# Norms, router logits and the second node table of a two-layer graph network follow tile by tile inside the stages that make their rows

## What was changed

A class `TileNorm` holds the steps of the norm by tile, with the variance, the root and the rows made in two halves of five tiles; three stages call it. `edge_sums` runs elu with the norm, the transposes and the logits of layer 0 behind it, adds its elu in fewer VectorE operations (ScalarE makes the part below zero), and sends 26 scatters; X + XN is added in the first node table's stage instead. The gather of the expert products moves out of `sparse_experts` and behind the test for overfull experts: for layer 0 into `collect_and_tabulate`, with the second norm and node table by tile, for layer 1 into `collect_and_store`, with the store by pairs of tiles. `conv_nodes` makes the transposes of the next tile while ScalarE works on this one, and takes in the third norm and the router of layer 1. The scatters are shared out anew: 26 in the edge sums, 8 and 84 in the experts (before 10 in the norm, 18 and 96), 16 in the node table (10 and 16 in norm and table), 186 in the attention (170).

```diff
+
+HALVES = ((0, NT // 2), (NT // 2, NT))
+
+
+class TileNorm:
...
+        self.o = Order(dve, self.measured)
+
+    def statistics(self, t):
+        self.o.mark(self.nc.vector.bn_stats(self.stats[:, t], self.m.X[:, t]))
+
+    def variance(self, k):
+        lo, hi = HALVES[k]
+        self.o.settle()
+        for t in range(lo, hi):
+            self.o.mark(self.nc.vector.bn_aggr(self.mv[:, t], self.stats[:, t]))
+        self.o.settle()
+        self.nc.vector.tensor_scalar(self.rstd[:, lo:hi], self.mv[:, lo:hi, 1], 1e-5, None, ALU.add).then_inc(self.var_made, 1)
+
+    def rows(self, dve, k):
+        lo, hi = HALVES[k]
+        dve.wait_ge(self.std_made, k + 1)
+        self.o.link(self.nc.vector.reciprocal(self.rstd[:, lo:hi], self.rstd[:, lo:hi]))
+        for t in range(lo, hi):
+            self.nc.vector.tensor_scalar(self.m.XN[:, t], self.m.X[:, t], self.mv[:, t, 0:1], self.rstd[:, t:t + 1],
+                                         ALU.subtract, ALU.mult).then_inc(self.normed, 1)
+
+    def root(self, act, k):
+        lo, hi = HALVES[k]
+        act.wait_ge(self.var_made, k + 1)
+        self.nc.scalar.activation(self.rstd[:, lo:hi], self.rstd[:, lo:hi], ACT.Sqrt).then_inc(self.std_made, 1)
+
+    def turn(self, pe, t):
+        pe.wait_ge(self.normed, t + 1)
+        if t >= 2:
+            pe.wait_ge(self.kept, t - 1)
+        for c in range(KC):
+            last = self.nc.tensor.transpose(self.turned_p[t % 2][:, c * P:c * P + TR], self.m.XN[:, t, self.src_cols(c)],
+                                            self.m.ident[0:TR, 0:TR])
+        last.then_inc(self.turned, 1)
+
+    def keep(self, act, t):
+        act.wait_ge(self.turned, t + 1)
+        self.nc.scalar.copy(self.m.XT[:, :, t * TR:(t + 1) * TR],
+                            self.turned_p[t % 2][:].rearrange("p (c n) -> p c n", c=KC)[:, :, 0:TR]).then_inc(self.kept, 1)
+
+    def logits(self, pe, t, log_p, br=None):
+
+        m, out = self.m, log_p[0:TR, t * N_EXP:(t + 1) * N_EXP]
+        pe.wait_ge(self.kept, t + 1)
+        for k in range(KC):
+            last = self.nc.tensor.matmul(out, m.XT[:, k, t * TR:(t + 1) * TR], m.Wr[:, k], start=(k == 0),
+                                         stop=(k == KC - 1 and br is None), skip_group_check=True)
+        if br is not None:
+            last = self.nc.tensor.matmul(out, m.ones[0:1, 0:TR], br, start=False, stop=True, skip_group_check=True)
+        return last
 
...
+                    o.mark(nc.vector.tensor_tensor(m.X[:, t], m.X[:, t], m.XN[:, t], ALU.add))
+                o.settle()
...
+                pool.wait_ge(attrs_kept, n_chunks)
+                pool.wait_ge(rows1_made, 2)
+                side(pool)
...
+                norm.begin(dve)
+                den = acc[:, :, D:W]
+                o.link(nc.vector.tensor_scalar(den, den, 1e-16, None, ALU.max))
+                o.link(nc.vector.reciprocal(den, den))
                 dve.wait_ge(bias_done, 1)
-                for t in range(NT):
+
+                def divide(t):
                     x = acc[:, t, 0:D]
                     o.link(nc.vector.tensor_tensor(x.rearrange("p (h d) -> p h d", h=H), x.rearrange("p (h d) -> p h d", h=H),
                                                    mid(acc[:, t, D:W], 2, HD), ALU.mult))
-                    o.link(nc.vector.tensor_tensor(x, x, bias_p[0:TR, :], ALU.add))
-                    if t >= 2:
-                        o.settle()
-                    nc.vector.tensor_scalar(g1[:, t % 2], x, 0.0, None, ALU.min).then_inc(pre, 1)
-                    o.mark(nc.vector.tensor_scalar(x, x, 0.0, -1.0, ALU.max, ALU.add))
-                    o.mark(nc.vector.tensor_tensor(m.X[:, t], m.X[:, t], m.XN[:, t], ALU.add))
+                    nc.vector.tensor_tensor(x, x, bias_p[0:TR, :], ALU.add).then_inc(pre, 1)
+                    dve.wait_ge(pre, t + 1)
+                    o.mark(nc.vector.scalar_tensor_tensor(out=m.X[:, t], in0=x, scalar=0.0, in1=m.X[:, t], op0=ALU.max,
+                                                          op1=ALU.add))
+
+                def fold(t):
                     o.settle()
-                    dve.wait_ge(expd, t + 1)
-                    o.link(nc.vector.tensor_tensor(x, x, g1[:, t % 2], ALU.add))
-                    o.link(nc.vector.tensor_tensor(m.X[:, t], m.X[:, t], x, ALU.add))
+                    dve.wait_ge(expd, 2 * t + 2)
+                    nc.vector.scalar_tensor_tensor(out=m.X[:, t], in0=g1[:, t % 2], scalar=-1.0, in1=m.X[:, t], op0=ALU.add,
+                                                   op1=ALU.add).then_inc(folded, 1)
+                    dve.wait_ge(folded, t + 1)
+                    norm.statistics(t)
+
+                for t in range(NT):
+                    divide(t)
+                    if t:
+                        fold(t - 1)
+                    if t == HALVES[0][1] + 1:
+                        norm.variance(0)
+                    if t == HALVES[0][1] + 2:
+                        norm.rows(dve, 0)
+                fold(NT - 1)
+                norm.variance(1)
+                norm.rows(dve, 1)
+                dve.wait_ge(logged, 1)
+                nc.vector.tensor_copy(m.logits[:], log_p[0:TR, 0:NT * N_EXP])
...
@@ -1395,9 +1491,29 @@
                     nc.scalar.copy(wts_p[n % 2], wts[:, n]).then_inc(wts_put, 1)
                     if n % 16 == 15 and n // 16 < n_chunks:
                         pack(n // 16)
+
+                def below(t):
+
+                    act.wait_ge(pre, t + 1)
+                    if t >= 2:
+                        act.wait_ge(folded, t - 1)
+                    nc.scalar.activation(g1[:, t % 2], acc[:, t, 0:D], ACT.Relu, scale=-1.0).then_inc(expd, 1)
+                    act.wait_ge(expd, 2 * t + 1)
+                    nc.scalar.activation(g1[:, t % 2], g1[:, t % 2], ACT.Exp, scale=-1.0).then_inc(expd, 1)
+
+                first = HALVES[0][1]
                 for t in range(NT):
-                    act.wait_ge(pre, t + 1)
-                    nc.scalar.activation(g1[:, t % 2], g1[:, t % 2], ACT.Exp).then_inc(expd, 1)
+                    below(t)
+                    if t == first + 1:
+                        norm.root(act, 0)
...
+                for t in range(2, first):
+                    norm.keep(act, t)
+                norm.root(act, 1)
+                for t in range(first, NT):
+                    norm.keep(act, t)
...
+                pe.wait_ge(route_in, 16 * route.n_loads)
+                for t in range(NT):
+                    norm.turn(pe, t)
+                    if t:
+                        norm.logits(pe, t - 1, log_p, br[:])
+                norm.logits(pe, NT - 1, log_p, br[:]).then_inc(logged, 1)
...
-        sparse_experts(nc, m, name, gated, w1s, w2, route, n_exp, K, caps, left, over, sides, b1, b2)
+        sparse_experts(nc, m, name, gated, w1s, w2, route, n_exp, K, caps, left, over, wts, fetch, y_dram, sides, b1, b2)
         with nc.If(nc.values_load(over, min_val=0, max_val=1) > 0):
             dense_experts(nc, m, f"{name}_dense", gated, w1s, w2, n_exp, left, b1, b2)
-
-
-def sparse_experts(nc, m, name, gated, w1s, w2, route, n_exp, K, caps, left, over, sides, b1, b2):
+        finish(wts, fetch, y_dram)
...
+                    pe.wait_ge(r_loaded, 16)
                     nc.tensor.transpose(y_p[0][:, 0:n_exp * FC], b1_rows[:],
                                         m.ident[0:n_exp * FC, 0:n_exp * FC]).then_inc(r_turned, 1)
-                for t in range(NT):
-                    out = log_p[0:TR, t * n_exp:(t + 1) * n_exp]
-                    for k in range(KC):
-                        last = nc.tensor.matmul(out, m.XT[:, k, t * TR:(t + 1) * TR], Wr[:, k], start=(k == 0),
-                                                stop=(k == KC - 1 and gated), skip_group_check=True)
-                    if not gated:
-                        last = nc.tensor.matmul(out, m.ones[0:1, 0:TR], br[:], start=False, stop=True,
-                                                skip_group_check=True)
-                last.then_inc(logged, 1)
-
                 pe.wait_ge(hits_made, 1)
...
+def collect_and_tabulate(nc, m, name, wts, fetch, y_dram, weights, blocks, scale, table, side):
...
         with s.block() as block:
-            back = [m.XN, W_all[0:TR, 0, 0:NT * D].rearrange("p (t d) -> p t d", t=NT) if K > 1 else None]
+            @block.sync
+            def _(sp):
+                for k, w in enumerate(weights):
+                    sp.dma_start(Ws[:, k], w).then_inc(loaded, 16)
+                for t in range(NT):
+                    sp.wait_ge(copied, t + 1)
+                    sp.dma_start(table[t * TR:(t + 1) * TR, :], rows_sb[:, t % 2]).then_inc(stored[t % 2], 16)
+                for b in range(2):
+                    sp.wait_ge(stored[b], 16 * NT // 2)
 
             @block.gpsimd
             def _(pool):
-                for j in range(J):
+                for t in range(NT):
                     nc.gpsimd.indirect_dma_start(
```

(235 more changed lines are left out.)

108 lines of the change are left out of this document (59 added, 49 removed).

## The program it belongs to

```python
# N = 1250 nodes, D = 512, 40000 edges
xn = _layernorm(x)
x = x + _L0_gnn_ref(xn, ...) + _L0_mix_ref(xn, ...)      # graph attention (+ elu + xn), linear attention
x = x + _L0_ffn_ref(_layernorm(x), ...)                  # 8 experts, the best one of each row
xn = _layernorm(x)
x = x + _L1_gnn_ref(xn, ...) + _L1_mix_ref(xn, ...)      # convolution over edges, linear attention
x = x + _L1_ffn_ref(_layernorm(x), ...)                  # 8 gated experts, the best two of each row
return x

def _L0_gnn_ref(...):        # x here is xn
    out = segment_sum(w * x_l[src], dst) + bias
    return elu(out) + x
def _L0_ffn_ref(...):
    logits = xt @ Wr + br;   idx = argmax(softmax(logits));   y = G * (relu(xt @ W1[idx] + b1) @ W2[idx] + b2)
def _L1_gnn_ref(...):
    xs = x[:, :128] @ W_in2f_s;   xv = x[:, 128:] @ W_in2f_v       # the second node table, gathered by edge
    agg = segment_sum(m_ij, idx_i)
    S = softplus(agg_s @ W1_s) - log 2;   V = agg_v @ W1_v;   return concat(S @ W2_s, V @ W2_v)
def _L1_ffn_ref(...):
    logits = flat @ router_w.T;   top 2, softmax;   y = (silu(x @ w_gate) * (x @ w_up)) @ w_down
```

## The kernel as it stood

| | us |
|---|---|
| time, median of 3 (lowest, highest) | 4265.28 (4262.11, 4280.04) |
| the profiled execution's own time; its span | 4267.8; 4266.0 |
| busy in the span: PE, DVE, ACT, POOL | 3440.1, 2339.7, 1312.8, 2023.5 |
| granted TensorE clock, mean of the span | 0.908 |

### One profiled run, no edit

The page is one execution under the profiler, slowest core; times in us unless marked ns, Lnnn a source line. Parts: engine busy times, 40 slices in busy tenths (PEclk is TensorE's granted clock), DMA queues, the critical chain, the costliest instruction groups (busy, mean ns, idle before and its releaser), DMA issues. The chain is left out here.

```text
span 4266.0 us, 40707 instructions
## 1 busy us (share of the span) xinstructions
PE 3440.1 (81%) x12665; PEld 1923.2 (45%) x12666; DVE 2339.7 (55%) x3390; ACT 1312.8 (31%) x2819; POOL 2023.5 (47%) x1879
## 2 busy tenths in 40 slices
PE   6879877898928988368278599999999963899993
PEld 6875423333404544244265244444444442345551
DVE  8752266898876777710221488888888823011111
ACT  0121004444410000101121177777777731000000
POOL 2767755666625777267577344444444402000002
PEclk9999988999968999769599799999999976899996
DMA  2011036777758777255311233333333304232312
GB/s 81 3 38 7 9 63 177 198 206 208 191 113 211 222 214 214 52 146 148 95 10 10 72 96 91 94 93 91 96 89 97 90 14 160 97 146 80 145 72 79
DMA packets 240700, 460.24 MB, mean 108 GB/s; under 512 B 103540, under 2 KB 114124, under 8 KB 240299
## 3 DMA queue, kind: packets, MB, share of 16 engines
q0 software_dynamic: 120000, 305.04, 28.1%
q1 hardware_dynamic: 120555, 153.32, 11.3%
HBM read 408.84 MB, written 48.61 MB: 107 GB/s over the span
## 5 line engine op out<-in xcount | busy, mean ns | idle before, releaser
L2301 PE MATMUL edges_sum_p<-edges_msg,edges_hot 128*125 128x512 f32 x1408 | 618.9, 592 | 1.6 <-DVE all_XT L2166 1.6
L2089 POOL DMA_INDIRECT edges_rows_g<-T,edges_idx x352 | 438.7, 1246 | 151.4 <-issue 82.2
L169 POOL DMA_INDIRECT rec<-sent_recs,sent_place x330 | 401.6, 1217 | 200.9 <-issue 103.4
L169 POOL DMA_INDIRECT rec<-sent_recs,all_place x320 | 384.5, 1202 | 213.6 <-issue 104.6
L1138 POOL DMA_INDIRECT gat_xl<-XL,gat_recs x360 | 346.9, 964 | 200.3 <-issue 106.3
L1415 PE MATMUL sums_sum_p<-gat_xl,sums_hot 128*125 128x512 f32 x720 | 399.8, 648 | 43.0 <-issue 40.6
L1715 PE MATMUL moe_up_p<-moe_xt,moe_W 128*128 128x512 f32 (+10 forms) x1280 | 397.1, 472 | 1.1 <-ACT moe_xt L1736 1.1
L2301 PEld LDWEIGHTS edges_sum_p<-edges_msg,edges_hot 128*125 128x125 f32 x1408 | 256.8, 187 | 301.3 <-issue 301.3
L2288 PE MATMUL edges_w_p<-edges_wf,edges_ht 128*128 128x512 f32 x704 | 320.8, 599 | 3.8 <-ACT edges_w_p L2237 3.8
L2225 ACT ACTIVATE edges_msg<-edges_msg,edges_recs 128x128 f32<-128x128 f32 x1056 | 317.7, 387 | 3.4 <-DVE edges_msg L2155 3.4
L1715 PEld LDWEIGHTS moe_up_p<-moe_xt,moe_W 128*128 128x128 f32 x1280 | 239.4, 192 | 162.0 <-issue 93.7
(11 more groups left out here) (433 smaller groups left out, 6066.4 us busy)
## 6 DMA issues: line engine op xcount, KB each, us to landing
moe_W<-in_L_ffn_W SPq DMA_DIRECT2D x16, 1024.0 KB
moe_W<-in_L_ffn_w_gate SPq DMA_DIRECT2D x8, 2048.0 KB, 8.2
moe_W<-in_L_ffn_w_up SPq DMA_DIRECT2D x8, 2048.0 KB, 12.8
moe_W<-in_L_ffn_w_down SPq DMA_DIRECT2D x8, 2048.0 KB, 17.7
scores_rows_r<-scores_rows SPq DMA_DIRECT2D x15, 750.0 KB
moe_rows<-moe_zeros SPq DMA_DIRECT2D x1, 6400.0 KB, 20.0
gat_xl<-XL,gat_recs POOLq DMA_INDIRECT x360, 3.8
edges_rows_g<-T,edges_idx POOLq DMA_INDIRECT x352, 3.7
```

The costliest lines, as they stand in the source:

```text
L169: self.nc.gpsimd.indirect_dma_start(out=self.dram[:, :], out_offset=IndirectOffsetOnAxis(ap=self.place[:, j:j + 1], axis=0), in_=self.recs ...
L2089: nc.gpsimd.indirect_dma_start(out=rows_g[:, b, q, :], out_offset=None, in_=table[:, :], in_offset=IndirectOffsetOnAxis(ap=idx[:, b, q:q + ...
L2301: last = nc.tensor.matmul(sum_p[0:TR, part * 512:(part + 1) * 512], hot[:, b, q], msg[:, b, q, F1 + part * 512:F1 + (part + 1) * 512], sta ...
```

## Timing with the edit

Change in run time: -2.8%.

The kernel after the change takes 4151.03 us (median; 4134.23 to 4161.61), beside 4263.69 us (4261.10 to 4280.04) for the one before on the same chip: 0.972 of the time, 95% interval 0.970 to 0.975, so 112.7 us less. 4156 was forecast.

A forecast was written before the change was run, and what follows sets the result against it. The prediction took the kernel as bound by latency, each tile waiting for all ten in four stretches. Savings of 22, 37, 40 and 17 us, 116 less 7 given back, made 109 us: 4156 us, between 4122 and 4198.

The forecast's parts named there:

- up to 7 back: First node table: X + XN moved into it, giving back up to 7 us of the saving.
- The 68 us forecast for the edge sums: Edge sums to logits: VectorE 36 us plus 6, then transposes and logits; 90.4 us becomes some 68, saved 22.
- The saving of 17 forecast at the end: Kernel end: the store, 22 us there, follows the gathers in pairs; saved 17 us.
- Scatters that outlast the products: Before the attention: GpSimd's last scatter, 12 us behind the copy, no longer sets the end; 16 added attention scatters cost nothing.
- The table stores: Last layer 0 expert copy to attention: ten stores at 3.1 us remain; 102.8 us becomes about 66, saved 37.
- The node products: the term that was mis-sized: Node products and router: a tile takes some 5.3 us, 17.06 us of logits move into loop or tail; saved 40.
- its rival: Whole kernel slower: ScalarE table reloads on most tiles (77 us), slow TensorE, scatters outlasting attention; 4282 us, chance of slower 0.02.
- its case for slower: New loops: TensorE staying at its slow clock costs 25 us, one part of a 4282 us outcome; chance of slower 0.02.
- The strongest case for slower: Table reloads 77 us, TensorE's slow clock 25, added scatters outlasting the attention 24: 4282 us; chance of slower 0.02.

## Afterwards

### Why the prediction was right, and which of its terms was mis-sized

**The main cause.** The change shortens four stretches between the kernel's big stages, in which engines waited for others to finish all ten tiles of 125 rows, or for the steps of one tile in line: edge sums to router, layer 0's experts to attention, node products to router, layer 1's experts to the end. They lost 24.7, 40.6, 35.4 and 19.5 us, 120 together; the first node table took 2 to 7 us back, and the kernel went from 4263.69 to 4151.03 us. The forecast said −22, −37, −40 and −17, up to 7 back, and 4156. Over the whole kernel work hardly changed, GpSimd and VectorE being as busy as they were to 0.4%. In the first stretch it did: the shorter elu, with X + XN moved ahead of it, took VectorE's busy time there from 56.9 to 42.0 us.

**Which part of the change carries it.** Undone one at a time, the steps following tile by tile were worth 38.7 us, the node products a tile ahead 33.3, the twelve scatters 17.0. With the three undone together the kernel took 4227.30 us, 76 above the change whole, so they overlap by some 13 us; the merged stages with their shorter elu are the other 36 (44 against the kernel before as measured beside it, 0.990 of its time, 0.987 to 0.994). No single part makes the gain, and each stretch owes it to another. With the stages merged and nothing else, the edge sums had 20.0 of their 24.7 us, most of it from the shorter elu: VectorE had the norm's variance ready 36.9 us behind the last sum and not 52.6. The stretch before the attention had 14.6 of 40.6; the twelve scatters (14.1) and following by halves (11.9) are the rest. The node products had 11.2 of 35.4, to which the tile ahead added 29.3, before the roots in the loop took 5.1 back. The end lost 4.2, and following by pairs made 23.7 there. What a meeting of all engines costs by itself no run shows.

**Following by halves pays at the end, hardly in the first stretch.** With all ten tiles taken as one half, the end is 23.9 us longer (VectorE idles 40.34 us for the last gather before its first addition, and one store follows all of them), the stretch before the attention 11.9, and the edge sums only 4.9. In the edge sums VectorE works without a gap until the last tile's statistics, and the second five tiles' transposes and logits (15.72 us) stay at the end. The second half's root, too, waits in ScalarE's queue behind the first half's copies: VectorE idles 5.75 us for it in the edge sums and 7.59 in the stretch before the attention, which the forecast did not have. The 68 us forecast for the edge sums was 65.7. The saving of 17 forecast at the end, with the store 22 us before it, was 19.5, and the store had stood 23.0 us before it.

**Scatters that outlast the products: right.** The prediction put 12 us of the stretch before the attention on GpSimd's last scatter starting behind the last expert copy, and held that 16 more scatters in the attention cost nothing. With twelve of them put back into the experts' products, that last scatter started 11.6 us behind the last copy, the gathers 13.2 us later than with the change, and the stretch was 14.1 us longer; the attention was 283.9 us long with 174 scatters and 288.1 with 186, and 285.6 to 288.3 in four other profiles with either number, so no cost shows in its length. The margin shrank from 26 us to 5.4, and to 2.4 in one run.

**The table stores: right in the sum, luck in the reason.** The prediction held that ten stores at 3.1 us each remain as the floor of that stretch. The copies that feed them were 3.16 us apart on average, but only six of the ten waited for a store, the others for TensorE, and the longest step (5.41 us) stood behind the second half's late root. With all ten tiles as one half the same copies came 2.38 us apart. So 3.1 us is no floor of the stores, and the 62.2 us measured for 66 forecast is no proof of it.

**The node products: the term that was mis-sized.** The forecast had 5.3 us a tile for all ten, the logits moved into the loop, and 40 us saved. The saving was 35.4, and that it came so near is luck, as two misses offset each other: without the second the stretch would have taken 78.0 us, 12 less than the 90 forecast, and the second cost 16.8. A tile is quicker than forecast, 4.95 us; but from the sixth interval on the tiles are 7.5, 7.5, 9.1 and 10.1 us apart. The norm's first root is a Sqrt in the middle of a loop of Exp and Ln. In the kernel before that loop has no table load; behind the Sqrt, Exp and Ln each load a table on every tile, eight loads of 1.28 us, with two more for the roots and one for the router's Exp. The first two of the long intervals are longer by just two loads (2.57 us); in the last two TensorE's products come late as well, at a granted clock of 0.66. With the root made by Ln and Exp instead, all these loads are gone, the tiles stay near 4.95 us and the stretch takes 78.0 us and not 94.8: the square roots with their loads cost 16.8 us, and the saving without them is 52. The forecast had table loads only in its rival, as some 60 loads and 77 us in all the stages; the whole kernel has 23 loads where it had 12, and eleven of them stand in this stretch, which had two. The Trainium skill, "ScalarE: Activation LUTs", "Table sets: the hidden batching unit", has the mechanism: functions are loaded as sets, exp and sqrt are in different ones, exp and ln can share one, so calls are to be batched by set. The loop without a root agrees with it (no load); the tiles behind the root show that Exp and Ln, though one set holds both, can still get a load each. Why they did is not shown.

**The clock.** The prediction left TensorE's slow clock to its case for slower (25 us lost); the clock rose instead. The same 364 products of this stretch took 78.74 us at a granted clock of 0.71 before and 66.27 at 0.77 after; 82.72 at 0.67 with norm and router in the loop but no tile ahead; 58.23 at 0.85 with the tile ahead and no table loads. The granted clock is a mean over time at 1.2 and at 2.4 GHz (after the change 1.00 from 3410 to 3424 us, 0.50 from 3445 to the end of the stretch), and the work around the products, its order and its table loads, went with how much there was of each. Moving norm and router into the serial loop alone, with the table loads that come with them, would have won 1.6 us (128.6 beside 130.2); the tile ahead took 33.8 off that, and TensorE's busy time fell by 16.5 with it (29.3 and 11.2 where no root stood in the loop). That is a third to a half of the gain as far as TensorE's work lies on the path, which was not measured.

**The strongest case for slower** occurred in one part of three: the table loads came, eleven more of them; the 16 scatters added to the attention cost nothing that shows in its length, and the clock in the node stretch rose.

### What to carry to other kernels

Where all engines meet between two stages, sum what each stretch takes from one named instruction to the next: such stretches lie on one line of time, and their savings add up (120 us of 4264 here). Merge the steps of a tile, then look which engine each tile waits for; a step put into a loop pays only where it doesn't hold up that engine. The order within one engine's program counts too: the second half's root stood behind the first half's copies on ScalarE, and VectorE waited 7.59 us for it in one stretch here. Before a function is put into a loop on ScalarE, look at whether it shares a table with the loop's other functions: a root of 0.2 us, twice, cost 16.8 us here, and writing it with the loop's own functions gave them back in that stretch.

### What the runs showed of the hardware

- A table load takes 1.283 us, and the next activation begins 0.02 us behind it (load 3428.38 to 3429.66, activation at 3429.68). The Trainium skill, "ScalarE: Activation LUTs", "What ACT_TABLE_LOAD costs", counts a drain beside the load, about 2.66 us for a switch of sets. In this trace a tile with two loads is 2.57 us longer than one without (7.52 and 4.95), so no drain shows, and the measurement decides.
- One foreign function made the loads of its neighbours appear too: two roots, ten loads, though no tile ahead of the first root has one. In the edge sums, whose loop has Relu and Exp but no Ln, the same root in mid-loop brought one load behind it, for the next Exp, and none on the tiles after that.
- 364 identical products took between 58 and 83 us of TensorE, at granted clocks of 0.85 and 0.67, with the work around them, its order and its table loads, as the only difference.
